# Attention on one core: scores and transposes issued in pairs instead of in turn

## The chip, the cores and the metric

The kernel runs on one core of a Trainium2 chip. The metric is the device time of one launch in microseconds (us), the median of several runs. The engines are TensorE (PE, with its weight loads as PEld), VectorE (DVE), ScalarE (ACT), GpSimd (POOL) and SyncE (SP), each with an instruction queue of its own. They meet in semaphores.

## What is computed

A gated block of cross attention and a mixture of experts over 8 sequences of 512 tokens of 1024 values. The change lies in the attention: 32 heads of 32 values, in 8 groups of 4 heads that share keys and values.

```python
q = X @ Wq.T + bq
k = encoder_output @ Wk.T + bk
v = encoder_output @ Wv.T + bv
scores = jnp.einsum('bgrqd,bgkd->bgrqk', q, k) / jnp.sqrt(jnp.float32(HD))
scores = jnp.where(causal_mask[None, None, None, :, :], -jnp.inf, scores)
scores = jnp.where(padding_mask[:, None, None, None, :], -jnp.inf, scores)
w = jax.nn.softmax(scores, axis=-1)
out = jnp.einsum('bgrqk,bgkd->bgrqd', w, v)
```

In front of it stands a layer norm and the projections, behind it the output projection, the router and the experts.

## The kernel before

The stages follow one another: projection of queries, projection of keys and values, `attention`, `close_attention` (output projection, norm and router), and `experts`, which takes most of the time. This case is about `attention` (L544 to L791). It has 64 items, one for each sequence and group (`STEPS`), and an item has four heads, `r` = 0 to 3. A head has four tiles of 128 queries by 512 keys, `n` = 0 to 3, so 16 tiles make an item.

For each tile this is done, in this order:

- TensorE computes the score tile (`scores`, L745), one matmul of 97 rows by 512 columns into one of three PSUM banks `s1`.
- VectorE adds the mask, scales, and takes the row's minimum (`masked`, L702), from PSUM into `sm[r]`. Behind it stands a small instruction that reads out the minimum.
- ScalarE takes the exponential and its sum (`exponentials`, L645).
- Once per head VectorE inverts the sums (`invert`, L708), and GpSimd multiplies the four tiles with them (`normalise`, L623).
- TensorE transposes the head: for each of four blocks of keys, `kt` = 0 to 3, four transposes of 128 x 128 (`transposes`, L756). Blocks 0 and 1 go to `tp[0]`, blocks 2 and 3 to `tp[1]`.
- ScalarE copies `tp[0]` (`left_keys`, L653) and VectorE `tp[1]` (`right_keys`, L714) from PSUM to SBUF.
- TensorE multiplies with the values (`values`, L767), a quarter of the previous item behind each head.

The order on each engine is written out by hand, with heads in flight at different depths. In one pass of the inner loop of TensorE (L778) the scores are those of the head three ahead (`item(i, r, 3)`), the transposes those of head `r` of item `i`, and the value products those of item `i - 1`. VectorE does in the same pass: the inversion for the head one ahead, the right-hand copy of the head before, then the four masks of the head three ahead (L723 to L734). ScalarE's exponentials are two heads ahead, and GpSimd's normalisation one.

Two waits on TensorE matter. A score waits until VectorE has read the tile that was last in its bank (L744, semaphore `s1_least`). Which bank a tile takes is written in two lines:

```python
BANK = [q % 3 for q in range(NQ - 1)] + [1]
REUSE = [next(d for d in range(1, NQ) if BANK[(q - d) % NQ] == BANK[q]) for q in range(NQ)]
```

`q` is `r * 4 + n`, the tile's number in its item. Nearly every tile reuses the bank of the tile three before it. Tile 15 takes bank 1, which tile 13 had, so there the distance is two, and it is two for tile 1 (after 15) as well. Tiles 12 to 15 are those of head 3, whose scores TensorE issues in the pass of `r` = 0. The second wait is that of the transposes: block 0 waits until the head is normalised and the left copy of the head before is done (L751, L752), block 2 until the right copy is done (L754).

In the first four items ScalarE and GpSimd also split the output weights into two parts, one chunk of 128 rows at `r` = 1 and `r` = 3 (L684, L636).

Of the kernel before, what the change touches and what calls it, by code (L numbers as in the profile page):

```python
# [40 lines left out]
ST = SEQ // P  # L41
# [39 lines left out]
def after(eng, sem, count):  # L81

    if not (isinstance(count, int) and count <= 0):
        eng.wait_ge(sem, count)
# [14 lines left out]
def in_fours(eng, n, body):  # L99


    for slot in range(4):
        body(slot, 0, slot)
    with eng.Fori(1, n // 4 - 1) as j:
        for slot in range(4):
            body(j * 4 + slot, j, slot)
    for slot in range(4):
        body(n - 4 + slot, n // 4 - 1, slot)


def within(i, n):

    return not isinstance(i, int) or 0 <= i < n
# [430 lines left out]
def attention(nc, first, o_cols, wo_t, w, ident):  # L544

    with ExitStack() as ctx:
# [33 lines left out]
        def item(i, r, ahead):  # L580

            return (i, r + ahead) if r + ahead < HPG else (i + 1, r + ahead - HPG)

        with nc.Block() as block:
            @block.sync
            def _(sp):
                def load(i, quarter, slot):

                    after(sp, s1_ready, (i - 1) * NQ)
                    carry(sp, ticks)  # L590
                    first.queries_and_keys(sp, i, (quarter + slot // RING) // 2, slot % 2)

                def load_values(i, slot):
                    after(sp, pv_ready, (i - (RING - 1)) * ST)
                    carry(sp, ticks)
                    sp.dma_start(vs[slot % RING][:, :, :], first.vv[i]).then_inc(v_in[slot % RING], 16)

                for i in range(2):
                    load_values(i, i)
                def load_weights(c):  # L600
                    sp.dma_start(w_raw[:, c % 2, :], wo_t[c * P:(c + 1) * P, :]).then_inc(w_in[c % 2], 16)

                for c in range(2):
                    load_weights(c)

                def step(i, quarter, slot):
                    if within(i + 2, STEPS):
                        load(i + 2, quarter, slot + 2)
                        load_values(i + 2, slot + 2)
                    for r in range(HPG):  # L610
                        c = chunk(i, r)
                        if c is not None and c + 2 < KC:
                            sp.wait_ge(w_lo, c + 1)
                            load_weights(c + 2)
                in_fours(sp, STEPS, step)
# [123 lines left out]
            @block.tensor  # L739
            def _(pe):  # L740
                def scores(i, r, slot, n):

                    q = r * ST + n
                    after(pe, s1_least, i * NQ + (q + 1 - REUSE[q]))  # L744
                    nc.tensor.matmul(s1[BANK[q]][:, :], qs[slot % 2][:, r, n * P:(n + 1) * P], ks[slot % 2][:, :],  # L745
                                     start=True, stop=True).then_inc(s1_ready, 1)

                def transposes(i, r, kt):

                    if kt == 0:  # L750
                        pe.wait_ge(p_norm, i * NQ + (r * ST + ST))  # L751
                        after(pe, pt_left, i * HPG + r)  # L752
                    elif kt == 2:
                        after(pe, pt_right, i * HPG + r)  # L754
                    for n in range(ST):
                        done = nc.tensor.transpose(tp[kt // 2][:, kt % 2, n * P:(n + 1) * P],  # L756
                                                   sm[r][:, n, kt * P:(kt + 1) * P], ident[:, :])
                    if kt % 2 == 1:
                        done.then_inc(tp_ready, 1)

                def values(i, quarter, slot, kt):
                    pe.wait_ge(pt_left if kt < 2 else pt_right, i * HPG + HPG)
                    if kt == 0:
                        pe.wait_ge(v_in[slot % RING], quarter * 16 + 16)
                        after(pe, pv_out, i)
                    for r in range(HPG):
                        done = nc.tensor.matmul(pv[r * HD:(r + 1) * HD, :], vs[slot % RING][:, kt, :],  # L767
                                                pt[slot % 2][:, kt, r, :], start=kt == 0, stop=kt == ST - 1,
                                                tile_position=(0, r * HD))
                    done.then_inc(pv_ready, 1)  # L770

                pe.wait_ge(qk_in[0], 112)
                for r in range(3):
                    for n in range(ST):
                        scores(0, r, 0, n)

                def step(i, quarter, slot):
                    for r in range(HPG):  # L778
                        k, head = item(i, r, 3)
                        if r == 1 and within(i + 1, STEPS):  # L780
                            pe.wait_ge(qk_in[(slot + 1) % 2], (quarter * 2 + (slot + 1) // 2) * 112 + 112)
                        for n in range(ST):
                            if within(k, STEPS):
                                scores(k, head, slot if r == 0 else slot + 1, n)
                            transposes(i, r, n)
                        if within(i - 1, STEPS):
                            values(i - 1, quarter + (slot - 1) // RING, slot - 1, r)
                    if not within(i + 1, STEPS):
                        for kt in range(ST):
                            values(i, quarter, slot, kt)  # L790
                in_fours(pe, STEPS, step)  # L791


# [1069 lines left out]
```

## Time and profile before

| what | value |
|---|---|
| runs, median | 5878.68 us (5878.29 to 5884.99, 3 runs) |
| profiled execution | 5886.95 us |
| its span, first to last instruction | 5885.4 us |
| mean granted clock of TensorE over the span | 0.987 |
| TensorE busy | 5715.7 us, 97% |
| VectorE busy | 2946.2 us, 50% |
| ScalarE busy | 2150.7 us, 37% |
| GpSimd busy | 1484.8 us, 25% |

The shares are means over stages with different limits. The attention stage fills about a sixth of the span, and only rows of that stretch tell what a change in it is worth. In the profile the score tile's PSUM tensor is named `a_s`, the transposes' `a_tp`, the minima `a_least`, the rows of probabilities `a_sm`. The end of a matmul is modelled, so its start is the safer number, and the distance of two starts tells what an instruction costs in a stream.

### The profile page before, as it was taken

Reading aid. Unit: us, or ns where it says so; the run is one execution under the profiler, and the core shown is the slowest. Engines: PE = TensorE matmul, PEld = TensorE weight load, DVE = VectorE, ACT = ScalarE, POOL = GpSimd, SP = SyncE. Lnnn points to the kernel's source line nnn. Section 1 sums busy time; section 2 is a strip of 40 time slices with the busy share of each in tenths; the row PEclk is TensorE's granted clock in tenths of the full one; section 3 lists DMA queues with packets and bytes.
Section 4 is the critical chain, followed back from the end, with each engine's and each line's share of the span. In section 5 each row is a group of like instructions: output and inputs, shape, how many; then the busy total and the mean of one; then the engine's idle time right before and its main releaser. Section 6 shows DMA issues by size and latency. Waiting matters only on the chain.

```text
span 5885.4 us, 93320 instructions
## 1 busy us (share of the span) xinstructions
PE 5715.7 (97%) x29592; PEld 4591.7 (78%) x29594; DVE 2946.2 (50%) x5123; ACT 2150.7 (37%) x4078; POOL 1484.8 (25%) x1906
## 2 busy tenths in 40 slices
PE   8999999999989978999999999999999999999998
PEld 7878666666678867777888888888888888888887
DVE  5433899999967761113333333333333333325545
ACT  2222899999922210002333333323233232321110
POOL 0012766666634424400000000000000000002322
PEclk9999999999999989999999999999999999999999
DMA  4345333333356655553444444434344334335555
GB/s 156 133 156 151 97 86 85 81 82 87 75 185 230 241 207 183 186 182 124 145 143 146 146 143 145 148 122 154 113 146 143 114 135 142 136 114 197 212 208 193
DMA packets 333372, 863.66 MB, mean 147 GB/s; under 512 B 69745, under 2 KB 113433, under 8 KB 332161
## 3 DMA queue, kind: packets, MB, share of 16 engines
q1 hardware_dynamic: 205056, 428.55, 23.2%
q0 software_dynamic: 61200, 206.36, 10.5%
q10 hardware_dynamic: 66960, 227.05, 9.9%
q8 instruction: 53, 0.87, 0.1%
q14 instruction: 103, 0.84, 0.0%
HBM read 622.05 MB, written 274.38 MB: 152 GB/s over the span
## 4 chain that ended last, share of the span: by engine, by line
PE 61%; DMA 2%; DVE 1%; issue 0%; ACT 0%; DVEq 0%; ACTq 0%; SPq 0%
PE e_gu L118 13%; PE e_gu L120 13%; PE e_gu L119 13%; PE e_y_ps L118 6%; PE e_y_ps L120 6%; PE e_y_ps L119 6%; PE e_xt_ps L1696 3%; DMA base_rows<-e_y_out 2%; PE e_at_ps L1784 1%; DVE e_y_out L1651 0%; PE e_xt_ps L120 0%; PE e_xt_ps L118 0%; PE e_xt_ps L119 0%; DVE e_y_out L1539 0%; DMA early_raw<-in_w 0%
## 5 line engine op out<-in xcount | busy, mean ns | idle before, releaser
L623 POOL TENSOR_SCALAR a_sm<-a_sm,a_rsum 128x512 f32<-128x512 f32 x1024 | 691.5, 695 | 308.5 <-DVE a_rsum L708 308.4
L645 ACT ACTIVATE a_sm<-a_sm,a_least 128x512 f32<-128x512 f32 x1024 | 735.9, 740 | 22.1 <-issue 22.1
L702 DVE CUSTOM_DVE_ANT_0 a_sm<-a_s,first_ms 128x512 f32<-128x512 f32 x1024 | 686.1, 691 | 20.2 <-PE a_s L745 14.5
L118 PE MATMUL e_gu<-early_w_hi,e_xt_hi 128*128 128x512 f32 x1712 | 678.5, 396 | 6.6 <-DVE e_xt_lo L133 6.6
L120 PE MATMUL e_gu<-e_w_lo,e_xt_hi 128*128 128x512 f32 x1712 | 668.8, 391 | 0.0
L119 PE MATMUL e_gu<-early_w_hi,e_xt_lo 128*128 128x512 f32 x1712 | 667.4, 390 | 0.0
L1668 DVE TENSOR_TENSOR e_act<-e_act,e_gu 128x512 f32<-128x512 f32 x177 | 121.7, 687 | 1088.5 <-ACT e_act L1478 1088.5
L1358 POOL COPY e_index<-e_tokens 128x1 int32 (+1 forms) x145 | 33.5, 231 | 2455.6 <-PE e_xt_ps L1696 2238.6
L756 PE MATMUL a_tp<-kept_ident,a_sm 128*128 128x128 f32 x4096 | 617.4, 273 | 13.1 <-POOL a_sm L623 7.2
L1478 ACT ACTIVATE e_act<-e_gu 128x512 f32<-128x512 f32 x177 | 105.4, 596 | 1335.3 <-PE e_gu L120 1335.3
L756 PEld LDWEIGHTS a_tp<-kept_ident,a_sm 128*128 128x128 f32 x4096 | 509.3, 140 | 96.2 <-POOL a_sm L623 11.4
L118 PE MATMUL e_y_ps<-e_w_hi,e_at_hi 128*128 128x512 f32 x1416 | 570.2, 403 | 7.3 <-DVE e_at_lo L133 7.3
L120 PE MATMUL e_y_ps<-e_w_lo,e_at_hi 128*128 128x512 f32 x1416 | 555.5, 392 | 0.0
L119 PE MATMUL e_y_ps<-e_w_hi,e_at_lo 128*128 128x512 f32 x1416 | 551.6, 390 | 0.0
L745 PE MATMUL a_s<-first_ks,first_qs 97*128 97x512 f32 x1024 | 501.3, 491 | 6.3 <-PEq L402 5.5
L118 PE MATMUL e_gu<-w_hi,e_xt_hi 128*128 128x512 f32 x1120 | 443.2, 396 | 0.0
L120 PE MATMUL e_gu<-w_lo,e_xt_hi 128*128 128x512 f32 x1120 | 437.1, 390 | 0.0
L119 PE MATMUL e_gu<-w_hi,e_xt_lo 128*128 128x512 f32 x1120 | 436.1, 389 | 0.0
L118 PEld LDWEIGHTS e_gu<-early_w_hi,e_xt_hi 128*128 128x128 f32 x1712 | 322.1, 188 | 70.9 <-DVE e_xt_lo L133 7.2
L120 PEld LDWEIGHTS e_gu<-e_w_lo,e_xt_hi 128*128 128x128 f32 x1712 | 321.9, 188 | 69.4
L119 PEld LDWEIGHTS e_gu<-early_w_hi,e_xt_lo 128*128 128x128 f32 x1712 | 322.5, 188 | 64.5
L745 PEld LDWEIGHTS a_s<-first_ks,first_qs 97*128 97x128 f32 x1024 | 194.7, 190 | 224.9 <-DVE a_least L702 210.6
(249 smaller groups left out, 11079.9 us busy)
## 6 DMA issues: line engine op xcount, KB each, us to landing
early_raw<-in_w SPq DMA_DIRECT2D x408, 512.0 KB, 4.9
y_rows<-e_y_out ACTq DMA_DIRECT2D x145, 512.0 KB, 2.6
first_qs<-q_parts SPq DMA_DIRECT2D x192, 256.0 KB
y_rows<-h_rows SPq DMA_DIRECT2D x66, 512.0 KB, 14.6
q_parts<-first_qs POOLq DMA_DIRECT2D x64, 512.0 KB, 2.9
early_w_hi<-h_cols SPq DMA_DIRECT2D x12, 2048.0 KB, 8.2
e_base<-base_rows ACTq DMA_DIRECT2D x48, 512.0 KB, 7.9
q_x_in<-in_x SPq DMA_DIRECT2D x32, 512.0 KB, 3.6
```

Of the source, the lines that this page charges most:

```text
L118: nc.tensor.matmul(out, a[0], b[0], start=first, stop=False)
L119: nc.tensor.matmul(out, a[1], b[0], start=False, stop=False)
L120: return nc.tensor.matmul(out, a[0], b[1], start=False, stop=last)
L623: nc.gpsimd.tensor_scalar(sm[r][:, n, :], sm[r][:, n, :], rsum[:, r, n:n + 1], 1.0, ALU.mult, ALU.mult).then_inc(p_norm, 1)
L645: nc.scalar.activation(sm[r][:, n, :], sm[r][:, n, :], ACT.Exp, bias=least[:, r, n:n + 1], scale=-1.0, accum_out=total[:, r, n:n + 1]).the ...
L702: nc.vector.tensor_tensor_reduce(out=sm[r][:, n, :], in0=s1[BANK[r * ST + n]][:, :], in1=ms[:, n, :], scale=-SCALE, scalar=3.0e38, op0=ALU ...
L745: nc.tensor.matmul(s1[BANK[q]][:, :], qs[slot % 2][:, r, n * P:(n + 1) * P], ks[slot % 2][:, :], start=True, stop=True).then_inc(s1_ready, 1)
L756: done = nc.tensor.transpose(tp[kt // 2][:, kt % 2, n * P:(n + 1) * P], sm[r][:, n, kt * P:(kt + 1) * P], ident[:, :])
L1478: nc.scalar.activation(act_sb[:, :], gu[:, 0, :], ACT.Silu).then_inc(silu_ready, 1)
L1668: nc.vector.tensor_tensor(act_sb[:, :], act_sb[:, :], gu[:, 1, :], ALU.mult).then_inc(act_ready, 1)
L1696: done = nc.tensor.transpose(xt_ps[:, c, :], x[:, c * P:(c + 1) * P], ident[:, :])
L1784: done = nc.tensor.transpose(at_ps[:, c, :], act_sb[:, c * P:(c + 1) * P], ident[:, :])
```

## The change

In the loop of TensorE the two inner statements are regrouped. Before, each of the four score tiles was followed by one block of four transposes. Now two score tiles are followed by two blocks, which are eight transposes, and this twice. Nothing else is touched: the waits inside `scores` and `transposes`, the banks and the other engines' orders are the same.

```diff
-                        for n in range(ST):
+                        for half in range(ST // 2):
                             if within(k, STEPS):
-                                scores(k, head, slot if r == 0 else slot + 1, n)
-                            transposes(i, r, n)
+                                for n in (2 * half, 2 * half + 1):
+                                    scores(k, head, slot if r == 0 else slot + 1, n)
+                            for n in (2 * half, 2 * half + 1):
+                                transposes(i, r, n)
                         if within(i - 1, STEPS):
                             values(i - 1, quarter + (slot - 1) // RING, slot - 1, r)
```

On TensorE, the pass of `r` = 0 in an early item, before. `a_s1_0` to `a_s1_2` are the three banks of scores, `a_tp0` and `a_tp1` the two halves of the transposes. In brackets stand the semaphores that an instruction waits for.

```order
L745 MATMUL a_s1_0<-first_ks1,first_qs1 128x512 [waits a_s1_least]
L756 MATMUL a_tp0<-kept_ident,a_sm0 128x128 [waits a_pt_left,a_p_norm]
L756 MATMUL a_tp0<-kept_ident,a_sm0 128x128 x3
L745 MATMUL a_s1_1<-first_ks1,first_qs1 128x512 [waits a_s1_least]
L756 MATMUL a_tp0<-kept_ident,a_sm0 128x128 x4
L745 MATMUL a_s1_2<-first_ks1,first_qs1 128x512 [waits a_s1_least]
L756 MATMUL a_tp1<-kept_ident,a_sm0 128x128 [waits a_pt_right]
L756 MATMUL a_tp1<-kept_ident,a_sm0 128x128 x3
L745 MATMUL a_s1_1<-first_ks1,first_qs1 128x512 [waits a_s1_least]
L756 MATMUL a_tp1<-kept_ident,a_sm0 128x128 x4
```

The same pass on TensorE in the changed kernel.

```order
L745 MATMUL a_s1_0<-first_ks1,first_qs1 128x512 [waits a_s1_least]
L745 MATMUL a_s1_1<-first_ks1,first_qs1 128x512 [waits a_s1_least]
L756 MATMUL a_tp0<-kept_ident,a_sm0 128x128 [waits a_pt_left,a_p_norm]
L756 MATMUL a_tp0<-kept_ident,a_sm0 128x128 x7
L745 MATMUL a_s1_2<-first_ks1,first_qs1 128x512 [waits a_s1_least]
L745 MATMUL a_s1_1<-first_ks1,first_qs1 128x512 [waits a_s1_least]
L756 MATMUL a_tp1<-kept_ident,a_sm0 128x128 [waits a_pt_right]
L756 MATMUL a_tp1<-kept_ident,a_sm0 128x128 x7
```

Four transposes that stood between the third score and the fourth now stand behind the fourth, and the second score stands ahead of the left-hand transposes and of their two waits. The fourth score goes to the bank of the second.

The next pass, `r` = 1, in the changed kernel. Here the fourth score goes to the bank of the first, as it does in the passes of `r` = 2 and 3.

```order
L745 MATMUL a_s1_0<-first_ks0,first_qs0 128x512 [waits a_s1_least,first_qk_in0]
L745 MATMUL a_s1_1<-first_ks0,first_qs0 128x512 [waits a_s1_least]
L756 MATMUL a_tp0<-kept_ident,a_sm1 128x128 [waits a_pt_left,a_p_norm]
L756 MATMUL a_tp0<-kept_ident,a_sm1 128x128 x7
L745 MATMUL a_s1_2<-first_ks0,first_qs0 128x512 [waits a_s1_least]
L745 MATMUL a_s1_0<-first_ks0,first_qs0 128x512 [waits a_s1_least]
L756 MATMUL a_tp1<-kept_ident,a_sm1 128x128 [waits a_pt_right]
L756 MATMUL a_tp1<-kept_ident,a_sm1 128x128 x7
```

The regrouping is the same in it, and the semaphores that each instruction waits for are those it waited for before.

## Rows read from the trace of the kernel before

**Rows 1.** The page, part 1: busy time, share of the span and instructions of each engine.
```profile
PE 5715.7 (97%) x29592; PEld 4591.7 (78%) x29594; DVE 2946.2 (50%) x5123; ACT 2150.7 (37%) x4078; POOL 1484.8 (25%) x1906
```

**Rows 2.** Windows: busy us of PE, PEld, DVE, ACT, POOL; granted clock; DMA share.
```profile
700.00:1600.00 900.00, 894.57 (x6366) 590.63 (x6359) 885.43 (x2274) 877.75 (x2105) 614.10 (x909) 1.00 0.35 84
605.00:1640.00 1035.00, 1015.89 (x7168) 668.88 (x7168) 996.75 (x2560) 998.73 (x2377) 710.48 (x1032) 0.99 0.35 84
```

**Rows 3.** Timeline, TensorE, passes r=0 and r=1: start us, us, what, count.
```profile
1303.06 0.50 PE L745 MATMUL a_s<-first_ks,first_qs 97*128 97x512 f32 x1
...
1304.43 0.48 PE L745 MATMUL a_s<-first_ks,first_qs 97*128 97x512 f32 x1
...
1305.18 0.50 PE L745 MATMUL a_s<-first_ks,first_qs 97*128 97x512 f32 x1
...
1307.05 0.51 PE L745 MATMUL a_s<-first_ks,first_qs 97*128 97x512 f32 x1
...
1307.75 0.48 PE L745 MATMUL a_s<-first_ks,first_qs 97*128 97x512 f32 x1
...
1308.42 0.47 PE L745 MATMUL a_s<-first_ks,first_qs 97*128 97x512 f32 x1
...
1309.95 1.06 PE L767 MATMUL a_pv<-a_pt,a_vs 128*32 128x512 f32 x8
1310.94 0.50 PE L745 MATMUL a_s<-first_ks,first_qs 97*128 97x512 f32 x1
```

**Rows 4.** Timeline, VectorE, the same two passes.
```profile
1305.05 0.08 DVE L702 DVE_READ_ACCUMULATOR2_ANT a_least<- 128x1 f32 x1
...
1306.49 0.08 DVE L702 DVE_READ_ACCUMULATOR2_ANT a_least<- 128x1 f32 x1
...
1306.58 1.19 DVE L714 COPY a_pt<-a_tp 128x1024 f32<-128x1024 f32 x1
1307.77 0.69 DVE L702 CUSTOM_DVE_ANT_0 a_sm<-a_s,first_ms 128x512 f32<-128x512 f32 x1
...
1308.42 0.69 DVE L702 CUSTOM_DVE_ANT_0 a_sm<-a_s,first_ms 128x512 f32<-128x512 f32 x1
...
1309.09 0.69 DVE L702 CUSTOM_DVE_ANT_0 a_sm<-a_s,first_ms 128x512 f32<-128x512 f32 x1
```

**Rows 5.** Timeline, all engines, the opening scores of attention.
```profile
608.03 0.69 DVE L702 CUSTOM_DVE_ANT_0 a_sm<-a_s,first_ms 128x512 f32<-128x512 f32 x1
...
608.64 0.08 DVE L702 DVE_READ_ACCUMULATOR2_ANT a_least<- 128x1 f32 x1
608.64 0.69 DVE L702 CUSTOM_DVE_ANT_0 a_sm<-a_s,first_ms 128x512 f32<-128x512 f32 x1
608.78 0.28 PEld L745 LDWEIGHTS a_s<-first_ks,first_qs 97*128 97x128 f32 x1 [0.32 <-DVE a_least L702]
```

**Rows 6.** Timeline, TensorE, expert stage: matmuls of 512 columns around four transposes (L1784).
```profile
3005.27 0.39 PE L120 MATMUL e_y_ps<-e_w_lo,e_at_hi 128*128 128x512 f32 x1
3005.50 0.60 PE L1784 MATMUL e_at_ps<-kept_ident,e_act 128*128 128x128 f32 x4
3005.85 0.48 PE L118 MATMUL e_gu<-w_hi,e_xt_hi 128*128 128x512 f32 x1
3006.17 0.40 PE L119 MATMUL e_gu<-w_hi,e_xt_lo 128*128 128x512 f32 x1
3006.40 0.40 PE L120 MATMUL e_gu<-w_lo,e_xt_hi 128*128 128x512 f32 x1
```

**Rows 7.** Groups by line, 605 to 1640 us: busy us, mean ns, idle before.
```profile
L756 PE MATMUL a_tp<-kept_ident,a_sm 128*128 128x128 f32 x4096 | 617.4, 273 | 13.1 <-POOL a_sm L623 7.2 <-ACT a_pt L653 5.4 <-DVE a_pt L714 0.3
```

**Rows 8.** Timeline, GpSimd's normalisation and ScalarE's left copy in the pass r=1.
```profile
1306.86 2.72 POOL L623 TENSOR_SCALAR a_sm<-a_sm,a_rsum 128x512 f32<-128x512 f32 x4 [1.29 <-DVE a_rsum L708]
...
1309.20 1.04 ACT L653 COPY a_pt<-a_tp 128x1024 f32<-128x1024 f32 x1
```

**Rows 9.** Waits in 605 to 700 us: who waited for whom, us, times, longest.
```profile
PEld a_tp L756 <- POOL a_sm L623: 9.6, 9, 2.0
```

## The prediction

> **What bounds the kernel now.** I read the views in this order: the page's head for the engines' shares, the table of windows for the attention stage, then the order of time on TensorE and on VectorE inside one attention step, then the waits. TensorE is busy 97% of the whole span [rows 1]. The change touches only the attention stage, which runs from about 605 to 1640 us, and there three engines stand close to full: in 700 to 1600 us TensorE is busy 894.57 of 900 us, VectorE 885.43 and ScalarE 877.75, at a granted clock of 1.00 [rows 2]. With shares like these it has to be found out which one paces the loop.
>
> Call one pass of TensorE's loop for one head a turn: four scores a, b, c, d (L745), 16 transposes (L756) and the value products (L767). Four turns are a step, and there are 64 steps. An ordinary turn goes from score a at 1307.05 to the next a at 1310.94, which is 3.89 us, and nothing in it is idle: scores stand 0.67 to 0.70 us apart, each with four transposes behind it, and the value products take 0.99 us [rows 3]. VectorE needs less than that. In the opening, where scores lie ready in advance, its masking operations follow each other every 0.61 us (608.03, 608.64) [rows 5]. Four of them, 0.09 us from the last read-out to the copy (1306.49, 1306.58) and 1.19 us of copy make 3.72 us [rows 4, 5]. In the steady loop its masks stand 0.65 and 0.67 us apart, and those of b and c 0.67 us after the start of their score (b 1307.75 and 1308.42, c 1308.42 and 1309.09) [rows 3, 4]. So VectorE waits for TensorE, and TensorE's own order is what sets the turn, with 0.17 us to spare on VectorE.
>
> One turn in four is longer. The step's first turn works on the last head of an item, whose score d goes to bank 1, as its score b did: reuse after two scores, where elsewhere it is three or four. There score d starts at 1305.18 in place of 1305.10 (0.67 after c), 0.13 us after the row in which VectorE reads out b's minimum (1305.05), and the turn takes 3.99 us [rows 3, 4]. The opening shows the same latency, 0.14 us from 608.64 to the weight load at 608.78 [rows 5]. This is a true wait on VectorE, small so far because the transposes between b, c and d fill the time.
>
> **The change part by part.**
>
> *The work on TensorE stays the same.* Both orders issue 1024 scores and 4096 transposes. Would the new neighbours be cheaper? No row of attention has two scores back to back at full clock, but the expert stage alternates the same kinds. Matmuls of 512 columns start 0.23 us apart (3006.17, 3006.40); from such a matmul to a transpose it is 0.23 (3005.27, 3005.50); and after four transposes the next starts at 3005.85 and the one behind it at 3006.17, 0.32 later [rows 6]. So a first matmul after transposes is shown about 0.09 us early, and that is given back at the next one. By that a score costs 0.23 and a transpose 0.11 (four in 0.60, less 0.27 for one, over three gaps) wherever they stand [rows 6, 7]. A pair with eight transposes then costs 0.46 + 0.88 = 1.34 us, against 2 x 0.67 = 1.34 now. I take a gain of 0.02 us in a turn for the fewer changes of kind, with 0 and 0.05 as its ends. An ordinary turn becomes 3.87 us.
>
> The trace has 0.23 us between such matmuls at full clock [rows 6]. The Trainium skill, in "TensorE: Matmul & The Clock Gate", section "Back-to-back issue gap", gives about 131 ns for a matmul of 512 columns in a stream of weight loads and matmuls. By that a second score would cost 0.10 us less, which is a rival below; the trace disagrees with it here.
>
> *Where everything lies in an ordinary turn.* Counted from score a: b at about 0.33 (the 0.32 of [rows 6]), the first transpose 0.23 later, the eight left-hand transposes up to 1.34, c at 1.36 (before: 1.37), d at 1.36 + 0.32 = 1.68 (before 2.04), eight transposes, value products at 2.88, next a at 3.87. Score d reuses the bank of a. Mask a can start at 0.67, ends its 0.61 at 1.28, and releases TensorE 0.14 later, at 1.42, before d wants to start at 1.68. So nothing waits. It does hang on when VectorE gets to mask a. Before, that was at 0.72, when the copy ended (1307.77) [rows 4]. Now c's mask starts at 1.36 + 0.67 = 2.03, d's at 2.64, and the end of the copy is at 2.03 + 2 x 0.61 + 0.09 + 1.19 = 4.53, which is 0.66 into the next turn. So mask a goes at 0.67.
>
> *The turn with the early reuse pays.* There d waits for mask b, and mask b can't be early. VectorE takes a at 0.67 and b at 1.28, reads b's minimum at 1.89, and TensorE is released at 1.89 + 0.14 = 2.03. Before, d stood at 2.12. It comes only 0.09 us earlier, but now eight transposes stand behind it where four did. After d the old turn needed 3.99 - 2.12 = 1.87 us; the new one needs 1.87 + 4 x 0.11 = 2.31. The turn becomes 2.03 + 2.31 = 4.34 us, against 3.99: **0.35 us longer**. The four transposes that used to lie ahead of d, between c and it, were the cover of that wait, and the change moves them behind the waiting instruction. What is queued there is the whole of TensorE's program, the right-hand transposes first, and behind them VectorE's copy and the next turn's scores. If mask a still went at 0.72, d would be released at 2.08 and the price were 0.40; if the release took nothing, it were 0.21. I keep 0.35.
>
> *Other waits that move.* The first transposes of a turn wait for the normalised rows and the left copy. GpSimd is done at 1306.86 + 2.72 = 1309.58 and ScalarE's copy at 1309.20 + 1.04 = 1310.24, while these transposes stand behind score a at 1310.94, and from now on behind score b too [rows 3, 8]. The right-hand ones wait for a copy that ends 0.66 into the turn and start at 1.91. All of these cost nothing, with margins of 0.7 us and more. The pair reaches ScalarE's left copy at the same time as before, since transpose eight ends where it did. DMAs are not moved.
>
> *The sum.* In a step: 0.35 - 3 x 0.02 = +0.29 us. Over 64 steps that is 18.6 us. The opening gives some back. Up to 700 us transposes wait nine times for GpSimd, 9.6 us in all [rows 9], since it also prepares the output weights. Behind a long turn such a wait is shorter by what the turn lost, and the second score now runs ahead of the wait, which saves up to 0.23 us at each. I therefore count 59 or 60 steps at 0.29 (17 us) and take 1 us off: **+16 us**. The profiled execution took 5886.95 us around a span of 5885.4 us; it would take 5903. The median of the three runs shown is 5878.68 us, 8 us less, so the forecast on that footing is 5878.7 + 16 = 5895 us. The likely case's own ends: 0.21 and a gain of 0.05 in every other turn give 64 x (0.21 - 0.15) = 4 us; 0.40 and no gain give 64 x 0.40 = 26 us.
>
> **The rivals.**
>
> *Absorbed, no difference (27%).* The wait exists, but fewer changes between scores and transposes give back 0.05 us in every turn, and the opening swallows its share: 59 x (0.35 - 4 x 0.05) = 9 us, so 5888 us. For it: gaps in a turn vary between 0.67 and 0.70 us [rows 3], and fewer changes of kind could level that. Against it: the expert rows add up without any cost for a change of kind [rows 6].
>
> *Faster (7%).* If a score right behind a score cost so little that TensorE needed 0.17 us less for a turn, VectorE would pace it at its 3.72. Three turns of 3.72 and one of 4.34 - 0.09 (one such pair lies behind its wait, the other ahead of it) make 15.41 us, against 3 x 3.89 + 3.99 = 15.66, which is 64 x 0.25 = 16 us less: 5863 us. The rows at 0.23 us speak against it, and nothing in attention at full clock speaks for or against. By the rule of the Trainium skill named above it would come out so.
>
> *Slower by more (within the slower chance, 8%).* If mask a were late, the ordinary turns would wait at d too. From mask a to the release is 0.75 us, so it decides from a mask a that starts later than about 0.93 after score a. Each 0.1 us beyond it costs 192 x 0.1 = 19 us, and the time would be 5914 us. It stood at 0.72 before [rows 4], and nothing in the new order delays it; only a late copy would, behind the late right-hand transposes of the long turn. There they end at about 3.42 and VectorE is free at 3.40, so that is close, but it hits one turn that has 0.3 us to spare.
>
> That the compiler restores the old order can be left out: the rows of the order in this document show scores in twos.
>
> **How the numbers follow.** The likeliest case is the reuse wait at its full size, 58%, 5895 us, with 5883 to 5905 as its own range. With the 8% of the larger loss, slower has 66%, no difference 27%, faster 7%. The bound between them is 0.2%, or 11.8 us, about what a measurement of this kernel can tell from no change, and the forecast of 16 us is only 4 us beyond it. The range of 5880 to 5906 leaves out the faster case, most of the larger loss, and the ends of the absorbed one, some 17% in all.
>
> **What would show it.** In the profile after: the ordinary turn at 3.87 us and the step's first turn at 4.34; in that turn score d 2.03 us after a, and 0.13 to 0.14 us behind the read-out of mask b; the second score of every other pair about 0.33 us behind its first, with eight transposes in about 1.04 us (seven gaps of 0.11 and the last one's 0.27); masks a and b 0.61 us apart in place of 0.65; the stage longer by 16 us and no other stage changed. I am wrong if two scores stand closer than 0.23 us where they follow another matmul, if mask a doesn't move from 0.72 to 0.67, if ordinary turns change by more than 0.05 us, or if the first turn is not the long one.

## The result

| what | before | changed |
|---|---|---|
| median of 10 runs each | 5879.6 us (5875.2 to 5886.1) | 5894.0 us (5891.6 to 5901.2) |
| span of the profiled execution | 5885.4 us | 5894.6 us |
| attention stage, start of the first score to start of the last value product | 605.8 to 1636.0: 1030.2 us | 607.8 to 1650.9: 1043.1 us |
| a step of the steady stage (four turns, medians) | 15.67 us | 16.01 us |

The changed kernel is slower by 14.4 us, a quarter of a percent: the ratio is 1.0025, with a 95% interval of 1.0016 to 1.0033. The interval excludes a ratio of 1, but its lower end lies under the 0.2% at which the prediction drew the line between "slower" and "no difference". The forecast was 5895 us, slower by 16 us. The attention stage alone is 13.0 us longer in the profiled executions, of which the rest of the span gives back some 4 us (it starts 2 us later, and what follows the stage is 6 us shorter). Runs of one kernel scatter by 10 us, so that part is no effect. Where the experiments below differ by a few microseconds I therefore read the stage, and not the whole time; each stage length comes from one profiled execution. Their ratios are to the kernel before as it ran beside them, with medians of 5884.0 us (the experiments on banks and order) and 5882.6 us (those on ScalarE's loop).

The waits of the changed kernel in its steady stretch, 700 to 1600 us: who waited for whom, us in total, times, longest. In the kernel before, no matmul of a score waited for VectorE in this stretch.

```profile
PEld a_s L745 <- DVE a_least L702: 191.6, 256, 0.8
...
ACT a_sm L645 <- issue: 22.7, 13, 1.8
PE a_s L745 <- DVE a_least L702: 13.6, 56, 0.3
DVE a_rsum L708 <- ACT a_sm L645: 7.9, 13, 0.7
DVE a_sm L702 <- PE a_s L745: 7.6, 43, 0.2
```

The third of these rows is new: 56 waits of up to 0.3 us, one in each step. It counts only the time in which no matmul was running; the first row, the weight loads' waits, is much the same before (191.9 us, 239 times), and the small lateness of score d before the change is in it. The windows view of the same stretch answers to [rows 2]: in 900 us VectorE's busy time has gone from 885.43 to 865.93 us and TensorE's from 894.57 to 886.44, at the same clock of 1.00.

```profile
700.00:1600.00 900.00, 886.44 (x6270) 584.73 (x6268) 865.93 (x2241) 872.97 (x2073) 604.20 (x896) 1.00 0.35 82
```

Now the order of time on TensorE in the changed kernel, to be laid beside [rows 3]: start us, us, what, and how many in a row. An ordinary turn first, from 1308.55, then the step's first turn, from 1312.42.

```profile
1308.55 0.73 PE L745 MATMUL a_s<-first_ks,first_qs 97*128 97x512 f32 x2
1309.12 1.04 PE L756 MATMUL a_tp<-kept_ident,a_sm 128*128 128x128 f32 x8
1309.91 0.71 PE L745 MATMUL a_s<-first_ks,first_qs 97*128 97x512 f32 x2
1310.46 1.04 PE L756 MATMUL a_tp<-kept_ident,a_sm 128*128 128x128 f32 x8
1311.42 1.07 PE L767 MATMUL a_pv<-a_pt,a_vs 128*32 128x512 f32 x8
1312.42 0.73 PE L745 MATMUL a_s<-first_ks,first_qs 97*128 97x512 f32 x2
1312.99 1.04 PE L756 MATMUL a_tp<-kept_ident,a_sm 128*128 128x128 f32 x8
1313.78 0.48 PE L745 MATMUL a_s<-first_ks,first_qs 97*128 97x512 f32 x1
1314.50 0.50 PE L745 MATMUL a_s<-first_ks,first_qs 97*128 97x512 f32 x1 [0.24 <-DVE a_least L702]
1314.84 1.04 PE L756 MATMUL a_tp<-kept_ident,a_sm 128*128 128x128 f32 x8
1315.81 1.07 PE L767 MATMUL a_pv<-a_pt,a_vs 128*32 128x512 f32 x8
1316.81 0.50 PE L745 MATMUL a_s<-first_ks,first_qs 97*128 97x512 f32 x1
```

The ordinary turn takes 1312.42 - 1308.55 = 3.87 us, with the pairs written as "x2". In the step's first turn the second pair is torn apart: score c at 1313.78, score d only at 1314.50, and the row says for whom it waited. The turn takes 1316.81 - 1312.42 = 4.39 us, where it took 3.99. VectorE in that turn:

```profile
1311.89 1.20 DVE L714 COPY a_pt<-a_tp 128x1024 f32<-128x1024 f32 x1
1313.14 0.69 DVE L702 CUSTOM_DVE_ANT_0 a_sm<-a_s,first_ms 128x512 f32<-128x512 f32 x1
1313.75 0.08 DVE L702 DVE_READ_ACCUMULATOR2_ANT a_least<- 128x1 f32 x1
1313.75 0.69 DVE L702 CUSTOM_DVE_ANT_0 a_sm<-a_s,first_ms 128x512 f32<-128x512 f32 x1
1314.37 0.08 DVE L702 DVE_READ_ACCUMULATOR2_ANT a_least<- 128x1 f32 x1
```

Mask a starts at 1313.14, mask b follows without a gap at 1313.75, b's minimum is read out at 1314.37, and 0.13 us later score d starts. The copy ahead of mask a ended at 1311.89 + 1.20 = 1313.09: VectorE stood idle for 0.05 us before mask a. That is the one place where the forecast's arithmetic differs, and it comes back below.

From the starts of the scores in the trace, from the 97th to the last, the median turns are:

| turn | before | changed |
|---|---|---|
| first of the step (`r` = 0) | 3.989 us | 4.383 us |
| `r` = 1 | 3.898 us | 3.879 us |
| `r` = 2 | 3.887 us | 3.876 us |
| `r` = 3 | 3.893 us | 3.870 us |

### The profile page after: what moved, and what is told of

Read it like the earlier page. It is cut to its first block, busy times and chain, and to the rows that moved or that the text cites. A ratio compares the mean times of both kernels' runs of the same rounds, so it can differ in the third digit from the quotient of the medians.

```text
span 5894.6 us, 93320 instructions
## 1 busy us (share of the span) xinstructions
PE 5719.7 (97%) x29592; PEld 4599.0 (78%) x29594; DVE 2941.3 (50%) x5123; ACT 2159.0 (37%) x4078; POOL 1482.3 (25%) x1906
## 4 chain that ended last, share of the span: by engine, by line
PE 61%; DMA 2%; DVE 1%; issue 0%; ACT 0%; DVEq 0%; ACTq 0%; SPq 0%
PE e_gu L118 13%; PE e_gu L120 13%; PE e_gu L119 13%; PE e_y_ps L118 6%; PE e_y_ps L120 6%; PE e_y_ps L119 6%; PE e_xt_ps L1698 3%; DMA base_rows<-e_y_out 2%; PE e_at_ps L1786 1%; DVE e_y_out L1653 0%; PE e_xt_ps L120 0%; PE e_xt_ps L119 0%; PE e_xt_ps L118 0%; DVE e_y_out L1541 0%; DMA early_raw<-in_w 0%
## 5 line engine op out<-in xcount | busy, mean ns | idle before, releaser
L702 DVE CUSTOM_DVE_ANT_0 a_sm<-a_s,first_ms 128x512 f32<-128x512 f32 x1024 | 670.2, 689 | 32.7 <-PE a_s L745 20.3
L756 PE MATMUL a_tp<-kept_ident,a_sm 128*128 128x128 f32 x4096 | 533.9, 273 | 3.8 <-POOL a_sm L623 3.7
L756 PEld LDWEIGHTS a_tp<-kept_ident,a_sm 128*128 128x128 f32 x4096 | 478.7, 141 | 71.2 <-POOL a_sm L623 8.2
L745 PE MATMUL a_s<-first_ks,first_qs 97*128 97x512 f32 x1024 | 393.3, 454 | 23.1 <-DVE a_least L702 17.3
L745 PEld LDWEIGHTS a_s<-first_ks,first_qs 97*128 97x128 f32 x1024 | 164.8, 190 | 259.5 <-DVE a_least L702 217.7
```

The lines of the kernel that those rows point to most:

```text
L702: nc.vector.tensor_tensor_reduce(out=sm[r][:, n, :], in0=s1[BANK[r * ST + n]][:, :], in1=ms[:, n, :], scale=-SCALE, scalar=3.0e38, op0=ALU ...
```

## The experiments

The theory to be tested, called the cover theory: the pairs cost nothing by themselves. The whole loss comes from one wait in each step, for a bank that is reused after two tiles, because the change moved the four transposes that covered it behind the waiting score. The rival: longer runs of one kind on TensorE cost something in every turn.

**The reuse moved to another tile.** The pairs stay, and the early reuse falls on score c.

```diff
-        BANK = [q % 3 for q in range(NQ - 1)] + [1]
+        BANK = [q % 3 for q in range(NQ - 2)] + [0, 2]
```

> The changed kernel with the banks of tiles 14 and 15 exchanged for 0 and 2, so that the reuse after two scores falls on tile 14 (score c, the first of a pair) and tile 0, and no longer on tile 15 (score d). Cover theory: in the step's first turn c waits for mask a, released at 0.72 + 0.61 + 0.14 = 1.47 us in place of 1.36, and d follows c by 0.32; that turn takes 3.99 us (4.38 in the changed kernel), the others stay at 3.88, and the attention stage takes 1029 us (before 1030.1, changed 1043.1); about 5878 us. Rival, pairs cost in themselves (longer runs of one kind on TensorE, later copies): the bank is of no matter, the turn stays near 4.38 and the time near 5894 us.

Measured: 5879.2 us, a ratio to before of 0.9991 (0.9982 to 1.0000); the stage 606.6 to 1632.1, 1025.5 us; the first turn 4.00 us, the others 3.87. In the timeline of TensorE, the turn from 1315.65:

```profile
1315.65 0.73 PE L745 MATMUL a_s<-first_ks,first_qs 97*128 97x512 f32 x2
1316.22 1.04 PE L756 MATMUL a_tp<-kept_ident,a_sm 128*128 128x128 f32 x8
1317.13 0.73 PE L745 MATMUL a_s<-first_ks,first_qs 97*128 97x512 f32 x2
```

Score c stands at 1.48 after a, and the second pair is whole again. Two numbers in a list take away the entire loss while every pair stays, so the pairs by themselves are not the cause. The stage is even shorter than I expected, 1025.5 against 1029 us.

**The same banks in the old order**, as a control.

> The kernel before with the other banks alone (tile 14 to bank 0, tile 15 to bank 2), a control for the run that had them with the pairs. Cover theory: with four transposes behind each score the reuse after two costs about the same at c as at d: c waits for mask a, 1.47 in place of 1.37, the step's first turn takes 3.99 to 4.00 us, the stage 1030 to 1031 us. If the banks by themselves made the kernel faster, the stage would be 1026 us or less, and the run with pairs would say nothing about the pairs.

Measured: the stage 606.8 to 1637.9, 1031.1 us, and a first turn of 4.02 us (one run: 5882.4 us beside 5885.9 us, one run of the kernel before). The banks alone bring nothing. The stage with the same banks and the pairs, 1025.5 us, is 5.6 us shorter, and that is the gain of the pairs.

**The cover put back.** Pairs everywhere but in the second half of the step's first turn.

```diff
-                        for half in range(ST // 2):
-                            if within(k, STEPS):
-                                for n in (2 * half, 2 * half + 1):
-                                    scores(k, head, slot if r == 0 else slot + 1, n)
-                            for n in (2 * half, 2 * half + 1):
-                                transposes(i, r, n)
+                        for group in ([0, 1], [2], [3]) if r == 0 else ([0, 1], [2, 3]):
+                            if within(k, STEPS):
+                                for n in group:
+                                    scores(k, head, slot if r == 0 else slot + 1, n)
+                            for n in group:
+                                transposes(i, r, n)
```

> Pairs everywhere except in the second half of the step's first turn, where the old order c, four transposes, d, four transposes is kept. Cover theory: d comes at 2.08 as in the changed kernel, but only four transposes stand behind it, so the turn takes 4.38 - 0.44 = 3.95 us, and the attention stage 1027 to 1029 us; 5876 to 5878 us. Rival, pairs cost in themselves: three of four turns and a half of the fourth are still in pairs, so at least three quarters of the loss stay: 5890 us or more.

Measured: 5879.5 us, ratio 0.9988 (0.9979 to 0.9997); the stage 605.7 to 1629.9, 1024.2 us; the first turn 3.94 us.

```profile
1315.46 0.47 PE L745 MATMUL a_s<-first_ks,first_qs 97*128 97x512 f32 x1
1315.78 0.60 PE L756 MATMUL a_tp<-kept_ident,a_sm 128*128 128x128 f32 x4
1316.19 0.51 PE L745 MATMUL a_s<-first_ks,first_qs 97*128 97x512 f32 x1
1316.53 0.60 PE L756 MATMUL a_tp<-kept_ident,a_sm 128*128 128x128 f32 x4
```

In that turn, which began with score a at 1314.11, score d stands 2.08 us after a, exactly as in the changed kernel. TensorE is released at the same time as there, but four transposes are done by then. The loss is gone with it, and the stage is 3 us shorter than the 1027 us that I expected at the least.

**The cover taken away, and nothing else.** The old order, except for the one pair c, d in the step's first turn (the groups are `[0], [1], [2, 3]` there and single ones elsewhere).

> The old order everywhere except in the second half of the step's first turn, where c, d and eight transposes stand together. Cover theory: this one pair of the eight of a step carries the whole loss: that turn takes 4.39 us, the others 3.89 as before, the attention stage takes 1045 us, 2 us more than the changed kernel; 5896 us. Rival, pairs cost in themselves: an eighth of the pairs brings an eighth of the loss, 2 us, 5881 us.

Measured: 5904.3 us, ratio 1.0030 (1.0020 to 1.0040); the stage 607.0 to 1657.6, 1050.6 us; the first turn 4.43 us, the others 3.89. One pair of the eight in a step brings more than the whole loss. The stage is 5.6 us longer than I expected. The turn is 0.05 us longer than that of the changed kernel, because there b is issued early and mask b starts at 1.33 us, while here b comes at 0.70 and its mask at 1.37; and the ordinary turns lack the small gain of the pairs. These two make a step of 16.10 us in place of 16.01, some 5.4 us of the stage, and the opening up to the 97th score takes 99.8 us where the changed kernel took 97.9.

**The dose raised.** Four scores, then sixteen transposes (the groups are `[0, 1, 2, 3]`).

> All four scores of a head, then all sixteen transposes: the dose is raised. Three banks hold three scores, so d must now wait for mask a in every turn. Cover theory: d at 0.72 + 0.61 + 0.14 = 1.47 us in the ordinary turns, then 0.34 + 15 x 0.11 + 0.20 + 1.00 us, 4.65 us a turn, and 5.25 us in the step's first turn where d waits for mask b at 2.08; a step takes 19.2 us against 15.67, so the attention stage is about 200 us longer and the time near 6080 us. Rival, pairs cost in themselves by the number of neighbours of one kind: the loss grows from 14 us to some 30 to 45 us, near 5920 us.

Measured: 6085.2 us in one run; the stage 605.8 to 1844.8, 1239.0 us; 4.65 us in the ordinary turns and 5.26 in the first. TensorE, an ordinary turn and the step's first one:

```profile
1303.12 0.96 PE L745 MATMUL a_s<-first_ks,first_qs 97*128 97x512 f32 x3
1304.60 0.50 PE L745 MATMUL a_s<-first_ks,first_qs 97*128 97x512 f32 x1 [0.51 <-DVE a_least L702]
1304.94 1.91 PE L756 MATMUL a_tp<-kept_ident,a_sm 128*128 128x128 f32 x16
1306.78 1.07 PE L767 MATMUL a_pv<-a_pt,a_vs 128*32 128x512 f32 x8
1307.77 0.97 PE L745 MATMUL a_s<-first_ks,first_qs 97*128 97x512 f32 x3
1309.86 0.50 PE L745 MATMUL a_s<-first_ks,first_qs 97*128 97x512 f32 x1 [1.11 <-DVE a_least L702]
```

Three banks take three scores, and the fourth waits in every turn: d at 1.48 us after a in the first, at 2.09 in the second. The stage is 208.8 us longer than before, and both turns are met to 0.01 us, by an arithmetic that knows nothing but the mask's 0.61 us, the release and what stands behind the waiting score. VectorE in the same run shows what mask a waits for:

```profile
1307.10 1.23 DVE L714 COPY a_pt<-a_tp 128x1024 f32<-128x1024 f32 x1 [0.64 <-PE a_tp L756]
1308.49 0.69 DVE L702 CUSTOM_DVE_ANT_0 a_sm<-a_s,first_ms 128x512 f32<-128x512 f32 x1 [0.17 <-PE a_s L745]
```

Its copy ended at 1308.33, and mask a still started only at 1308.49, 0.72 us after score a at 1307.77. So 0.72 us is the way from a score that stands behind value products to its mask, not the end of the copy.

**ScalarE's pauses.** The steps account for a longer loss than the stage shows: from the 97th score on there are 57 first turns that are 0.394 us longer and 174 others that are 0.018 us shorter, which makes 19.4 us, while the stage is 13.0 us longer. Looking turn by turn for those that leave the median, I found the same pattern in both kernels: 13 places, every fourth item, at which ScalarE stands still. Of the kernel before, ScalarE first and then TensorE behind it:

```profile
1316.65 1.05 ACT L653 COPY a_pt<-a_tp 128x1024 f32<-128x1024 f32 x1
1319.26 0.72 ACT L645 ACTIVATE a_sm<-a_sm,a_least 128x512 f32<-128x512 f32 x1 [1.56 <-issue]
```
```profile
1322.82 0.50 PE L745 MATMUL a_s<-first_ks,first_qs 97*128 97x512 f32 x1
1323.62 0.66 PE L756 MATMUL a_tp<-kept_ident,a_sm 128*128 128x128 f32 x4 [0.30 <-ACT a_pt L653]
```

ScalarE pauses 1.56 us for nothing that the profile shows, and one turn later the transposes wait for its left copy: they start 0.80 us after score a, where 0.34 is usual. The turns that leave the median add up to 9.8 us in the kernel before, 0.75 us for each of the 13 places, and to 4.1 us in the changed kernel, 0.32 us for each. How long TensorE's weight loads waited for the left copy in 700 to 1600 us shows the same; the kernel before comes first, with the pauses themselves in its first row:

```profile
ACT a_sm L645 <- issue: 22.1, 13, 2.1
PEld a_tp L756 <- ACT a_pt L653: 9.5, 13, 1.0
```
```profile
PEld a_tp L756 <- ACT a_pt L653: 4.1, 13, 0.4
```

Not all of the 0.75 us is ScalarE's. At the same places the kernel before has a first turn (`r` = 0) that is 0.12 us longer than the others of its kind, one turn ahead of the wait for the left copy. There VectorE comes late to mask a, 0.88 us after score a in place of 0.72, and score d follows at 2.24 in place of 2.13, through the same early reuse that this case is about:

```profile
1318.72 0.50 PE L745 MATMUL a_s<-first_ks,first_qs 97*128 97x512 f32 x1
```
```profile
1319.60 0.68 DVE L702 CUSTOM_DVE_ANT_0 a_sm<-a_s,first_ms 128x512 f32<-128x512 f32 x1
```
```profile
1320.96 0.50 PE L745 MATMUL a_s<-first_ks,first_qs 97*128 97x512 f32 x1
```

The changed kernel doesn't have this lengthening. In the turn that waits for ScalarE the pause costs 0.63 us in the kernel before and 0.32 us in the changed one. The longer first turn has given ScalarE time. The other runs agree: the cost is 0.79 us where the first turn takes 3.94 us (the cover put back), 0.68 at 4.00 (the reuse moved), 0.23 at 4.43 (the cover taken away) and 0.08 at 5.26 (four scores, then sixteen transposes). To test whether the pauses belong to the loop, ScalarE's loop runs over eight items instead of four, with the same work:

```diff
+def in_eights(eng, n, body):
+
+    for slot in range(8):
+        body(slot, slot // 4, slot % 4)
+    with eng.Fori(1, n // 8 - 1) as j:
+        for slot in range(8):
+            body(j * 8 + slot, j * 2 + slot // 4, slot % 4)
+    for slot in range(8):
+        body(n - 8 + slot, n // 4 - 2 + slot // 4, slot % 4)
...
-                in_fours(act, STEPS, step)
+                in_eights(act, STEPS, step)
```

On the kernel before:

> The kernel before, with ScalarE's loop of attention over eight items in place of four; the work and its order are the same. ScalarE pauses 1.6 to 2.1 us at 13 places in the steady stage, one for each jump back of its loop, and TensorE then loses 0.5 to 0.9 us in the turn behind, 9.7 us in all. Loop theory: 5 jumps are left, the pauses fall from 13 to 5 and the stage is 8 x 0.75 = 6 us shorter, 1024 us; 5874 us. Rival, the pauses come after so many instructions whatever the loop: 13 pauses stay and the time is that of before.

On the changed kernel:

> The changed kernel with ScalarE's loop over eight items. Theory that the long turn absorbs a part of each pause: TensorE loses only 0.3 us at a pause here (4.1 us in all), so eight fewer pauses bring 8 x 0.32 = 2.6 us, the stage takes 1040.5 us, and the distance between changed kernel and before grows from 13 to about 16.5 us of the stage. Rival, nothing is absorbed and the smaller figure is chance: the gain is 6 us as in the kernel before and the distance stays at 13 us.

Measured: before with eights, the stage 606.3 to 1631.2, 1024.9 us, 5.3 us less; the time 5876.9 us, ratio 0.9997 (0.9988 to 1.0006), from which nothing follows by itself. Changed with eights, the stage 606.6 to 1646.9, 1040.3 us, 2.8 us less; 5893.0 us, ratio 1.0019 (1.0010 to 1.0028). The waits of the two in 700 to 1600 us, before first (lines are shifted by eleven in these kernels):

```profile
ACT a_sm L656 <- issue: 8.7, 5, 1.9
...
PE a_tp L767 <- ACT a_pt L664: 1.9, 5, 0.5
```
```profile
ACT a_sm L656 <- issue: 8.7, 5, 1.8
```

Five pauses are left of 13, in both. They belong to the jump back of ScalarE's loop; what ScalarE does in them no run shows. The distance between the two kernels' stages grew from 13.0 to 15.4 us, less than the 16.5 I expected but in the direction of the theory: the longer turn absorbs a part of each pause. The expectations used 0.75 us a pause for the kernel before. The 0.12 us of the first turn stay at all 13 places in this run, so only 0.63 us could go with a pause: 8 x 0.63 = 5.1 us, against 5.3 measured, and a distance of 13.0 + 8 x (0.63 - 0.32) = 15.5 us, against 15.4.

**Toward a better version.** Both findings together: pairs, the cover put back, ScalarE's loop over eight items.

> Pairs except in the second half of the step's first turn, and ScalarE's loop over eight items. A step of 15.58 us as without the longer loop, and 5 pauses of about 0.8 us in place of 13: the stage 1024.2 - 6.2 = 1018 us, some 12 us below the kernel before; 5868 us. If the shorter steps leave ScalarE without slack, the gain is smaller: its work is 15.3 us a step.

Measured: 5870.1 us, ratio to before 0.9978 (0.9969 to 0.9987); the stage 608.6 to 1626.5, 1017.9 us. This is faster than both kernels, by 0.22% against the kernel before, and the stage is met to 0.1 us.

The same with score d where its own place is later than the release: six transposes ahead of it, two behind.

```diff
+                            late = r == 0 and group[0] == 2
...
+                            if late:
+                                transposes(i, r, 2)
+                                transposes(i, r, 3, 0, 2)
+                                if within(k, STEPS):
+                                    scores(k, head, slot, 3)
+                                transposes(i, r, 3, 2, ST)
```

> As the run with pairs, cover and ScalarE's loop over eight items, but in the step's first turn six transposes stand ahead of score d and two behind it. Cover theory: d's own place is 1.36 + 0.23 + 6 x 0.11 = 2.25 us, later than the release at 2.08, so the wait is gone and the turn takes 3.88 us in place of 3.94, a step 15.51 us; the stage would be 1018 - 4 = 1014 us. Rival, a new bound takes over: VectorE gets to mask d at 2.92 in place of 2.77, so its copy ends 0.15 later and ScalarE, with 15.3 us of work a step, has hardly any slack; then the step stays at 15.58 and the stage at 1018 us or above.

Measured: 5871.0 us, ratio 0.9979 (0.9970 to 0.9988); the stage 608.4 to 1624.7, 1016.3 us. The turn on TensorE:

```profile
1313.09 0.48 PE L756 MATMUL a_s<-first_ks,first_qs 97*128 97x512 f32 x1
1313.41 0.82 PE L769 MATMUL a_tp<-kept_ident,a_sm 128*128 128x128 f32 x6
1313.99 0.48 PE L756 MATMUL a_s<-first_ks,first_qs 97*128 97x512 f32 x1
1314.31 0.38 PE L769 MATMUL a_tp<-kept_ident,a_sm 128*128 128x128 f32 x2
```

The wait is gone, and the turn takes 3.88 us as expected. But the step is 15.54 us and not 15.51, since mask a of the next turn comes at 0.86 in place of 0.72 and that turn takes 3.91; and a pause of ScalarE now costs up to 0.9 us. Of the 4 us expected 1.6 came. The two versions can't be told apart by their times.

## Why the prediction was right, and where it was not

The time, the sign and the main mechanism held. One step failed and one cost was left out, and their errors in part cancelled, so that the forecast lies so near is partly luck. By its own steps:

- **TensorE paces the loop, with a little room on VectorE: held.** TensorE's own order set the ordinary turns in every run but the one with four scores together, where they waited for mask a, and where only banks or cover were changed the turns moved as TensorE's arithmetic says.
- **A score costs 0.23 us and a transpose 0.11 us wherever they stand: held.** The row "1308.55 0.73 ... x2" with the transposes at 1309.12 shows two scores in 0.57 us behind value products, against 0.34 for one. The ordinary turn was put at 3.87 us and measured 3.870 to 3.879. The gain in an ordinary turn is 0.018 us on the mean where I took 0.02. The remark that a first matmul behind transposes is shown 0.09 us early is not shown by any run, and the sums over whole groups don't need it.
- **Mask a moves from 0.72 to 0.67 us: this step failed.** I took the time from a score to its mask, 0.67 us, from score c, which stands behind transposes. Score a stands behind value products, and there it is 0.72 us. Before, the copy ended at 0.72 as well [rows 4], and I read the one as the cause of the other. The run with four scores together separates them. So the release came at 2.08 and not 2.03, and the long turn cost 0.39 us instead of 0.35. The prediction had named this as the sign that would prove it wrong, and had given 0.40 us as the price in that case.
- **The wait on the bank in the step's first turn, at the price of the transposes moved behind it: held.** Forecast 4.34 us, measured 4.383; the difference is the 0.05 us of the step above, to 0.01 us.
- **A step longer by 0.29 us: mis-sized.** It measured 0.341 us, 0.394 in the first turn less 0.053 in the other three.
- **The opening pays nothing and gives back 1 us: held.** From the first score to the 97th the stage took 98.9 us before and 97.9 us after.
- **What was missing: ScalarE's pauses.** The forecast put them at nothing: it took ScalarE's left copy as safe by 0.7 us from one turn that no pause precedes. Yet their sign stands in [rows 2]: 877.75 of 900 us busy, and 22.1 of the other 22.25 us are the 13 pauses. The turns out of line cost the kernel before 9.8 us and the changed one 4.1, and that is why the 19.4 us shrink by 5.7 us: some 4 us, 13 x (0.63 - 0.32), because a pause costs less, and 1.5 us because the 0.12 us at these places are gone. The opening takes off another 1.0 us and the end of the stage adds 0.3, which makes the 13.0 us that the stage measured. The two misses, +3 us in the step and -6 us in the pauses, offset each other in part; with the step right and the pauses unknown the forecast would have been about 5897 us (5878.7 + 19.4 - 1).

Of the rivals, the absorbed one had its mechanism in the wrong place. Fewer changes of kind don't give back 0.05 us a turn, but something did absorb a part, namely the time that the longer turn gives ScalarE. The faster rival fell with the 0.23 us. By the rule of the Trainium skill, "TensorE: Matmul & The Clock Gate", section "Back-to-back issue gap", of about 131 ns for a matmul of 512 columns in a stream, two scores in a row should stand closer; in the run with four scores together b and c start 0.23 us apart (median), with nothing between them, so in this kernel the measurement decides against it. The larger loss fell too: in the changed kernel no ordinary turn waited at d, with a release at 1.47 us and d at 1.68.

## What to carry to other kernels

When instructions of an in-order queue are regrouped, look at each wait in the group and count what stands ahead of it and behind it. A wait doesn't get longer when its cover is moved behind it; the cover is merely no longer done in the meantime, and nearly its whole time is the price, here 0.39 of 0.44 us. With a ring of buffers that starts anew for each item and whose length doesn't divide the number of tiles, some tiles have a shorter reuse than the others (here two of 16, one of which stood where it mattered), and they decide how far work can be drawn together. Which tiles they are can be chosen, and here the choice cost nothing.

Where an engine other than the pacing one is nearly full, look at what its idle time consists of. ScalarE's were pauses of its own, and because the longer turn absorbed a part of each, they hid some 4 of the 19.4 us that the turns added.

## What the runs showed of the hardware

- A score matmul that stands behind the value products (four narrow tiles side by side) reaches VectorE 0.72 us after its start (changed kernel, mask a, with the copy done 0.05 us earlier), one behind transposes 0.67 us (masks b and c of the kernel before). The 0.05 us was enough to shift a release.
- ScalarE pauses 1.6 to 2.1 us at each jump back of its loop in attention: 13 pauses with a loop over four items, 5 with one over eight. In the kernel before, 0.63 us of each reached TensorE, in the changed one 0.32.
- A matmul of 512 columns that stands right behind a transpose is shown 0.03 us after that transpose's start, and the next matmul 0.32 us behind it instead of 0.23. No run shows whether the first start is recorded too early. Sums over start times have to run over whole groups.
